# Masking causal scores on TensorE before the exponential, instead of the probabilities on GpSimd after it

## The edit

In layer 0, a second mask (`maskT`, the transpose of the first, with -1e30 where the key is later than the query) is made at the start, and each score unit whose first query tile lies on the diagonal gets a further product, identity times `maskT`, accumulated onto its first 128 columns ahead of the exponential. The selects on the probabilities are gone, and the product with V waits for the exponentials alone. GpSimd, which has then only the three DMA issues of each group's sums, makes them as soon as their inputs are there instead of at set steps. In layer 0 normalization moves from step 8 to step 6, and the output products from steps 8 to 11 to steps 7 to 10; for layer 1 the constants stay 8 and 9.

```diff
--- before.py
+++ after.py
@@ -44,8 +44,7 @@
 V_EXTRA, BAND_EXTRA = 480, 300
 UNITS = 4
 S_SLOTS, PROB_SLOTS = 3, 16
-FOLD_AT, INVERT_AT, STORE_AT, SPREAD_AT = (2, 2), (4, 5), (5, 6), (6, 7)
-NORM_AT, OUT_AT = (8, 8), (8, 9)
+INVERT_AT, NORM_AT, OUT_AT = (4, 5), (6, 8), (7, 9)
 TURN_LATER = 2
 ROW_MAX = 2
 TB = 125
@@ -674,6 +673,7 @@
         sb, ps = buffers(nc, own, f"attn{layer}")
         if causal:
             mask = sb("mask", [P, P], BF16)
+            maskT = sb("maskT", [P, P], BF16)
         else:
             junk = sb("junk", [P, 4, S], BF16)
         qst = [sb(f"q_rows{g}", [P, GH, S], BF16) for g in range(G)]
@@ -896,18 +896,12 @@
         out_done = lambda hg: aux_no["out", hg, 3] + 1
         times = lambda g: g // G + 1
 
-        crossed = lambda r, kt: causal and kt // 4 == r
-        masked_by, given = {}, 0
-        for x in places:
-            given += UNITS * crossed(*x[1:])
-            masked_by[x] = given
-
         names = [f"qk{g}_in" for g in range(G)] + [f"v{g}_in" for g in range(G)] + [f"m{g}_in" for g in range(G)]
         with phase(nc, *names, "fixed_in", "masks_ready", "made", "cleared", "aux_full", "aux_free", "negm_ready",
-                   "scores_full", "probs_ready", "masked", "pv_done", "acc_moved", "folded", "inverted", "stored", "spread",
+                   "scores_full", "probs_ready", "pv_done", "acc_moved", "folded", "inverted", "stored", "spread",
                    "normed", "rows_out", "chain") as (block, *sems):
             qk_in, v_in, m_in = sems[0:G], sems[G:2 * G], sems[2 * G:3 * G]
-            (fixed_in, masks_ready, made, cleared, aux_full, aux_free, negm_ready, scores_full, probs_ready, masked,
+            (fixed_in, masks_ready, made, cleared, aux_full, aux_free, negm_ready, scores_full, probs_ready,
              pv_done, acc_moved, folded, inverted, stored, spread, normed, rows_out, chain_sem) = sems[3 * G:]
             FIXED_IN = 16 * G * (1 if causal else 2)
 
@@ -963,6 +957,9 @@
                 bank = psS[:, n % S_SLOTS, 512 - (q1 - q0):512]
                 mm = pe.matmul(bank, kst[g % G][0:KS, j, kt * P:(kt + 1) * P], qst[g % G][0:KS, j, q0:q1],
                                start=True, stop=True)
+                if causal and q0 == kt * P:
+                    mm = pe.matmul(bank[:, 0:P], t.ident_bf[:], maskT[:], start=False, stop=True,
+                                   skip_group_check=True)
                 if not causal:
                     o = kt * P - 64
                     c0, c1 = max(q0, o), min(q1, o + BAND)
@@ -975,10 +972,7 @@
             def times_v(pe, g, r, kt):
 
                 n = unit_no(g, r, kt, 0)
-                if causal and crossed(r, kt):
-                    pe.wait_ge(masked, masked_by[g, r, kt])
-                else:
-                    pe.wait_ge(probs_ready, n + UNITS)
+                pe.wait_ge(probs_ready, n + UNITS)
                 if kt == 0:
                     if 2 * g + r:
                         pe.wait_ge(acc_moved, 2 * g + r)
@@ -1005,7 +999,7 @@
             @block.tensor
             def _(pe):
                 if causal:
-                    pe.wait_ge(masks_ready, 1)
+                    pe.wait_ge(masks_ready, 2)
                 for x in order:
                     kind, g, i = x[0:3]
                     if kind == "score":
@@ -1089,45 +1083,21 @@
                     chain(pool.memset(mask[:], 0.0))
                     pool.affine_select(out=mask[:], in_=mask[:], compare_op=ALU.is_ge, fill=NEG,
                                        base=0, pattern=[[-1, P]], channel_multiplier=1).then_inc(masks_ready, 1)
+                    chain(pool.memset(maskT[:], 0.0))
+                    pool.affine_select(out=maskT[:], in_=maskT[:], compare_op=ALU.is_ge, fill=NEG,
+                                       base=0, pattern=[[1, P]], channel_multiplier=-1).then_inc(masks_ready, 1)
                 pool.wait_ge(cleared, 1)
-
-                def clear_above(n, kt):
-
-                    pool.wait_ge(probs_ready, n + 1)
-                    at = kt * P % 512
-                    cols = prob[:, n % PROB_SLOTS, at:at + P]
-                    pool.affine_select(out=cols, in_=cols, compare_op=ALU.is_ge, fill=0.0, base=0, pattern=[[1, P]],
-                                       channel_multiplier=-1).then_inc(masked, 1)
-
-                def fold_of(g):
+                for g in range(NG):
                     pool.wait_ge(acc_moved, 2 * (g + 1))
                     if g:
                         pool.wait_ge(spread, SPREAD * g)
                     fold_sums(pool, g, folded)
-
-                def store_of(g):
                     pool.wait_ge(inverted, g + 1)
                     store_inverse(pool, stored)
-
-                def spread_of(g):
                     pool.wait_ge(stored, 16 * (g + 1))
                     if g:
                         pool.wait_ge(normed, g)
                     spread_inverse(pool, spread)
-
-                for s, (g, r, kt) in enumerate(places):
-                    if crossed(r, kt):
-                        for u in range(UNITS):
-                            clear_above(s * UNITS + u, kt)
-                    if g and s % NS == FOLD_AT[layer]:
-                        fold_of(g - 1)
-                    if g and s % NS == STORE_AT[layer]:
-                        store_of(g - 1)
-                    if g and s % NS == SPREAD_AT[layer]:
-                        spread_of(g - 1)
-                fold_of(NG - 1)
-                store_of(NG - 1)
-                spread_of(NG - 1)
                 pool.wait_ge(spread, SPREAD * NG)
```

## What the kernel has to compute

```python
q, k, v = (proj(Wq), proj(Wk), proj(Wv))      # 16 heads of 16
q = _apply_rope(q, cos, sin)
k = _apply_rope(k, cos, sin)
scores = jnp.einsum('bhqd,bhkd->bhqk', q, k) * scale
causal = jnp.tril(jnp.ones((Sv, Sv), dtype=bool))
scores = jnp.where(causal[None, None], scores, -jnp.inf)
attn = jax.nn.softmax(scores, axis=-1)
out = jnp.einsum('bhqk,bhkd->bhqd', attn, v)
```

## The kernel as it stood

| | before |
|---|---|
| median of 3 runs | 3052.3 us (3046.41 to 3053.73) |
| profiled execution | 3053.73 us, span 3051.9 us |
| TensorE busy | 2475.0 us (81%) |
| VectorE busy | 1588.8 us (52%) |
| ScalarE busy | 1278.5 us (42%) |
| GpSimd busy | 637.2 us (21%) |
| causal mask on probabilities (L1099) | 512 selects of 128x128, 157.5 us of GpSimd |
| exponential (L1051, both layers) | 1792 units, 880.6 us of ScalarE |

### One profiled run, no edit

The page is one execution under the profiler, slowest core; times in us unless marked ns, Lnnn a source line. Parts: engine busy times, 40 slices in busy tenths (PEclk is TensorE's granted clock), DMA queues, the critical chain, the costliest instruction groups (busy, mean ns, idle before and its releaser), DMA issues. The chain is left out here.

```text
span 3051.9 us, 48333 instructions
## 1 busy us (share of the span) xinstructions
PE 2475.0 (81%) x17025; PEld 1571.1 (51%) x17027; DVE 1588.8 (52%) x2943; ACT 1278.5 (42%) x2738; POOL 637.2 (21%) x1060
## 2 busy tenths in 40 slices
PE   4674999989975099999974879999999999983375
PEld 2341344444334099999972525555555555543253
DVE  4586666666624211111106577677676777615533
ACT  0341655555542033333322516565565565650032
POOL 7351333333321611111110000000000000001443
PEclk6785999999985599999996959999999999995577
DMA  4245434343201323422413752232232232005255
GB/s 114 83 145 130 73 66 67 64 69 64 45 11 39 110 94 107 132 93 95 134 45 127 243 100 33 40 61 43 40 61 43 38 56 49 17 12 120 91 158 192
DMA packets 216134, 252.17 MB, mean 83 GB/s; under 512 B 38348, under 2 KB 166428, under 8 KB 215765
## 3 DMA queue, kind: packets, MB, share of 16 engines
q1 hardware_dynamic: 175126, 171.30, 25.6%
q0 software_dynamic: 19776, 44.22, 4.6%
q10 hardware_dynamic: 20992, 33.56, 3.3%
HBM read 276.12 MB, written 87.74 MB: 119 GB/s over the span
## 5 line engine op out<-in xcount | busy, mean ns | idle before, releaser
L1051 ACT ACTIVATE attn_prob<-attn_ps_scores_and_out 128x512 f32<-128x512 f32 (+3 forms) x1792 | 880.6, 555 | 700.9 <-PE attn_ps_scores_and_out L964 377.2
L777 DVE CUSTOM_DVE_ANT_0 attn_junk<-attn_ps_aux,all_bias_strip 128x1024 bf16<-128x1024 f32 x512 | 617.0, 1223 | 216.8 <-PE attn_ps_aux L755 211.8
L755 PE MATMUL attn_ps_aux<-attn_k_rows,attn_q_rows 96*128 96x512 bf16 (+3 forms) x1792 | 531.0, 378 | 90.7 <-DMA attn_k_rows<-qk_parts 69.2
L964 PE MATMUL attn_ps_scores_and_out<-attn_q_rows,attn_k_rows 122*128 122x512 bf16 (+4 forms) x1792 | 564.6, 362 | 16.3 <-ACT attn_prob L1051 12.8
L771 DVE TENSOR_REDUCE attn_mx<-attn_ps_aux 128x1 f32<-128x640 f32 (+6 forms) x352 | 352.8, 1025 | 134.3 <-PE attn_ps_aux L758 132.5
L971 PE MATMUL attn_ps_scores_and_out<-all_band,all_ident_r 128*128 128x192 f32 (+2 forms) x1280 | 340.4, 360 | 0.0
L755 PEld LDWEIGHTS attn_ps_aux<-attn_k_rows,attn_q_rows 96*128 96x128 bf16 x1792 | 135.6, 100 | 377.3 <-issue 104.7
L1517 ACT ACTIVATE experts_hidden<-experts_ps_hidden,kept_b 128x128 f32<-128x128 f32 x568 | 161.8, 368 | 347.2 <-PE experts_ps_hidden L1470 347.2
L971 PEld LDWEIGHTS attn_ps_scores_and_out<-all_band,all_ident_r 128*128 128x128 f32 x1280 | 245.4, 194 | 72.4 <-issue 1.1
L1000 PE MATMUL attn_ps_scores_and_out<-attn_prob,attn_v 128*32 128x256 f32 x4096 | 274.5, 385 | 0.7 <-ACT attn_prob L1051 0.7
L1470 PEld LDWEIGHTS experts_ps_hidden<-experts_xT_tile,experts_w 128*128 128x128 f32 x2272 | 266.4, 193 | 7.5 <-DMA experts_w<-L_ffn_W 3.9
(11 more groups left out here) (234 smaller groups left out, 2517.8 us busy)
## 6 DMA issues: line engine op xcount, KB each, us to landing
experts_w<-L_ffn_W ACTq DMA_DIRECT2D x142, 1024.0 KB
qk_parts<-proj_part SPq DMA_DIRECT2D x192, 128.0 KB, 2.3
attn_q_rows<-qk_parts SPq DMA_DIRECT2D x192, 128.0 KB, 4.1
attn_k_rows<-qk_parts SPq DMA_DIRECT2D x192, 128.0 KB, 6.6
v_rows<-proj_v_stage SPq DMA_DIRECT2D x16, 1024.0 KB, 4.8
attn_v<-v_rows SPq DMA_DIRECT2D x32, 512.0 KB, 8.1
combine_y_rows<-y_rows SPq DMA_DIRECT2D x24, 512.0 KB, 7.8
experts_x_tile<-x_rows SPq DMA_DIRECT2D x71, 128.5 KB, 2.1
```

Of the source, the lines that this page charges most:

```text
L755: mm = pe.matmul(cols[:, h, k0:k1], qst[g % G][0:PROD, j + h, qt * P:(qt + 1) * P], kst[g % G][0:PROD, j + h, k0:k1], start=True, stop=True)
L777: dve.tensor_tensor_reduce(junk[:, n % 4, :], bank, t.bias_strip[:, at:at + S], 1.0, NEG, ALU.add, ALU.max, mx[:, g % 2, c:c + 1]).then_in ...
L964: mm = pe.matmul(bank, kst[g % G][0:KS, j, kt * P:(kt + 1) * P], qst[g % G][0:KS, j, q0:q1], start=True, stop=True)
L1051: act.activation(prob[:, n % PROB_SLOTS, at:512], psS[:, n % S_SLOTS, at:512], ACT.Exp).then_inc(probs_ready, 1)
```

## On the chip

The kernel now needs 0.55% more time.

| | before | after |
|---|---|---|
| median of 6 runs | 3050.95 us (3046.41 to 3057.1) | 3068.7 us (3060.01 to 3079.9) |
| profiled execution's span | 3051.9 us | 3063.9 us |
| GpSimd busy | 637.2 us | 480.2 us |
| PE matmuls | 17025 | 17539 |

The kernel became slower: ratio 1.0055, 95% interval 1.0031 to 1.008. I had forecast 3037 us, and at most 3066.

The account below looks back on a forecast made before the run. The prediction took TensorE to set the pace in layer 0's attention. Its terms, +24 (mask products) - 22 (selects' wait) - 5 (fold) - 12 (normalization wait) = -15 us, led from 3052 to 3037 us, range 3018 to 3066.

Parts of the forecast that it names:

- Moving the normalization two steps ahead and the output product only one: Layer 0's attention: the output product no longer stands right behind normalization; of TensorE's 17.5 us wait, 12 us counted as gained.
- TensorE was taken to set the pace: Layer 0's attention: TensorE busy 54.39 of 60 us, at full clock in the stretch shown, so it sets the pace.
- the 512 mask products: Layer 0's score units on TensorE: 512 x 0.06 = 31 us added, some falling into waits, so 24 us counted.
- The wait for the selects: Layer 0's probabilities-times-V on TensorE: waits for GpSimd's selects, 31 us over 619 us, go; 22 us counted as gained.
- an earlier fold of the sums: Layer 0: fold no longer issued behind masks, so VectorE's 14.9 us wait stops; TensorE may see 5 us of gain.
- The rival with 3070 us: Layer 0's attention: +31 us products, -10 us mask wait, -3 us rest with ScalarE starved, giving 3070 us; slower had chance 0.26.
- Layer 1: Layer 1's attention: no mask product and GpSimd's instructions keep their order, so nothing was expected to change there.

## Looking back

### Why the prediction was wrong

The forecast was 15 us faster; the change made the kernel 17.8 us slower (3050.95 to 3068.7 us, ratio 1.0055).

**Main cause.** The change moves layer 0's normalization from step 8 to step 6 of the next group. In one group of the trace VectorE reached it 4.5 us after the inversion of the sums, while the chain between the two (store the inverses to memory, broadcast them back in four transfers) took 6.8 us. So VectorE stands for the broadcast, 25.9 us in the 14 groups between 340 and 860 us, where the kernel before did not wait at all, with reductions of row maxima queued behind. TensorE, which has two banks for row maxima and takes its work in order, stands with it (its wait there went from 13.6 to 33.0 us), and then ScalarE. Moving the two steps alone, with the selects left on GpSimd, gave 3071.49 us (1.0074); the mask on TensorE with both steps left at 8 gave 3054.97 us (1.0019).

With the steps as changed but the normalization made independent of the broadcast, the kernel took 3034.88 us, ratio 0.9944 instead of 1.0055, about 34 us less. Of these, 6.4 us are the last group's wait at the end of the stage, which the kernel before has too. Some 5 us are TensorE's clock: in the kernel after it was at half speed for 20.5 us between 340 and 860 us, with TensorE busy for 19.7 us of them, and with the wait removed for 10.2 us, busy for 9.8 us (estimate: half of the difference in busy time). The rest, about 22 us, is left as the cost of the new waits themselves, more than the whole loss.

**Moving the normalization two steps ahead and the output product only one was to shrink TensorE's wait behind it and gain 12 us. This step failed.** The wait did go, in the trace: the row of TensorE waiting for the normalization, 17.5 us, has no counterpart after. What I left out is that the normalization has an input of its own. I priced whom it makes wait and not what it waits for. The trace of the kernel before had the price, at the end of the stage, where nothing hides it: the reciprocal started at 896.77 and the normalization at 903.47, with a wait of 6.35 us for the broadcast.

```profile
896.77 0.35 DVE L1064 RECIPROCAL attn_sums_folded<-attn_sums_folded 128x32 f32<-128x32 f32 x1 [12.66 <-DMA attn_sums_folded<-attn_oT]
897.42 0.56 POOL L794 DMA_DIRECT2D attn_one_over_sums_rows<-attn_sums_folded  x1 [2.50 <-DVE attn_sums_folded L1064]
899.54 1.95 POOL L799 DMA_DIRECT2D attn_one_over_sums<-attn_one_over_sums_rows  x4 [1.56 <-DMA attn_one_over_sums_rows<-attn_sums_folded]
903.47 1.23 DVE L804 TENSOR_TENSOR attn_on<-attn_oT,attn_one_over_sums 128x1024 f32<-128x1024 f32 x1 [6.35 <-DMA attn_one_over_sums<-attn_one_over_sums_rows]
```

The inversion stands at step 4 and the normalization now at step 6. Two of twelve steps of a group of 38 us are 38 x 2 / 12 = 6.3 us on average, less than these 6.7; that division would have shown that the move is not free.

The Trainium skill's page "DMA: Bandwidth & Descriptors" (Anatomy of one DMA — SWDGE (gpsimd) path) gives about 2.0 us as the fixed part of each transfer issued this way, whatever its size. The trace is near it, the store a little faster: in one group of the kernel after the store landed 1.7 us after its issue, the broadcasts 2.6 us.

**TensorE was taken to set the pace, and the 512 mask products to cost 24 us of the 31 us of their length.** With the normalization at step 8 they cost 19.3 us (3055.0 us with them, 3035.7 without any mask), so the size was about right there; some 7 us of it are again the clock (between 340 and 860 us 30.7 us at half speed with them, 17.1 without, busy for 30.7 and 16.7; an estimate). With it at step 6, leaving all of them out gave nothing back (3070.1 us against 3068.7 with them). That is not shown to be room on TensorE. Without the products its clock was at half speed for 51.2 us between 340 and 860 us instead of 20.5, which by the busy time in these stretches (49.0 and 19.7 us) is worth some 15 us, an estimate. The prediction had no term for the clock; it had read full speed in one stretch of 60 us.

**The wait for the selects, 26.2 us in 520 us of trace, was to give back 22 us, and an earlier fold of the sums 5 us more.** Mis-sized. With the steps left at 8 and 8, no mask at all and the transfers of the sums issued at once, the kernel gained 15.2 us (3035.7 against 3050.9), and that holds both terms. Part of the wait only changed its cause: once the selects were gone, TensorE waited for ScalarE's exponential instead (2.5 us before, 9.3 us after, in 520 us).

**The fold.** VectorE's wait for it fell only from 14.9 to 10.5 us. GpSimd did issue it earlier: in one group of each trace, 0.3 us after the second half of the sums was moved (685.69, 685.98) instead of 5.2 us after (679.45, 684.64). But it took longer to land, 7.5 us instead of 3.6 (see below), and most of the lead was lost.

**The rival with 3070 us** named nearly the measured time, but by luck, for it had other reasons: all 31 us of the products, 10 us from the selects' wait, and a ScalarE starved by the earlier output product. At step 8 the products cost 19.3 us and the selects 15.2 us, and with only the output product put back to step 8 the kernel stayed slow, 3063.52 us (1.0048 against 1.0055; the intervals overlap, so a small part of the loss may be the output product's). The wait for the broadcast was not in it.

**Mask alone.** On TensorE instead of GpSimd, the steps left where they were, the mask is a small loss: 3054.97 against 3050.92 us, ratio 1.0019 (1.0007 to 1.0032). Products for 19.3 us replace a wait of 15.2 us.

**Layer 1** was expected to be unchanged, and the trace agrees: the profiled span grew by 12.0 us, and layer 0's last products with V were already 12.6 us late.

I haven't shown what each group would gain by a normalization at step 7, or by an earlier inversion; neither was tried. The kernel with the fixed factor leaves out the true normalization of layer 0, so it is no kernel to use. It lies 0.75% (1.0019 less 0.9944), about 23 us, below the kernel with the mask on TensorE and both steps at 8. Of these, 6.4 us are again the last group's wait, and some 10 us the clock (30.7 us at half speed there, all of them busy, against 10.2 us with 9.8 busy; an estimate), so the early steps without the wait are worth little by themselves.

### What to carry to other kernels

Before an instruction is moved ahead in an in-order engine's list, add up the chain that makes its input and compare it with the time between the two places; where the chain ends in transfers, look for a spot in the trace at which nothing hides it (here the last group, 6.7 us). When a wait shows on an engine that shares few buffers with the busiest one, price it at nearly its full length: here 26 us of new waits of VectorE cost about 22 us, although VectorE was busy only two thirds of the stage. And before a level time is read as "this work was free", compare the granted clock of the two kernels: 512 products taken out returned nothing here while the mean clock fell from 0.880 to 0.872.

### What the runs showed of the hardware

TensorE's clock fell right behind its own waits. Between 340 and 860 us the eight kernels show 51 falls from full speed to 0.50, each during a wait of TensorE of 1.5 to 2.7 us or within 1.6 us after one, for the row maxima's banks or for the normalization. In the kernel after, a wait of 2.64 us ended at 702.61 and the clock was at 0.50 from 703.79 to 707.20; eight output products starting at 703.60 took 3.63 us, and eight at full speed (at 480.29 in the kernel with no mask at steps 6 and 7) 1.99 us. Not every wait had a fall behind it: between 320 and 880 us the kernel after had 14 waits of over 1.2 us and 5 falls, the same kernel with the products taken out 15 and 11. So a wait of the busiest engine can cost more than its length. No run separated what makes one wait drop the clock and another not.

In one group of the kernel after, the 16 KB fold of the sums took 7.5 us from issue (685.98) to landing, in a stretch in which the 16 DMA engines were busy loading a later group's queries, keys and values; the store that followed, with the engines mostly idle, took 1.7 us. The DMA view of the kernel after, 684 to 700 us (the first row in 40 slices, tenths busy; then issues, KB each, us to landing):

```profile
DMA  9999999999998999999991000000101006514600
...
attn_one_over_sums<-attn_one_over_sums_rows POOLq DMA_DIRECT2D x4, 64.0 KB, 2.6
attn_sums_folded<-attn_oT POOLq DMA_DIRECT2D x1, 16.0 KB, 7.5
attn_one_over_sums_rows<-attn_sums_folded POOLq DMA_DIRECT2D x1, 16.0 KB, 1.7
```

In the kernel before, 683 to 695 us, the fold was issued at 684.64, when the loads were nearly over, and landed in 3.6 us:

```profile
DMA  9989999999900000000000020000007175570000
...
attn_sums_folded<-attn_oT POOLq DMA_DIRECT2D x1, 16.0 KB, 3.6
```

Over the 32 folds of both layers the median is 7.1 us in the kernel after and 3.5 us in the kernel before, the shortest 2.2 and 2.1 us. So to issue a small transfer at once was of little use here while large loads were under way. No run took the loads away, so that they are what slows it is argued from the traces.
